# Moving the next unit's projections, gate and softplus to other slots of the first mixer phase

## The edit

In the front of the next unit, the gate's projection now comes before the convolution: ScalarE copies its raw result out of PSUM (`f_graw`) and applies the gate's SiLU later on the copy, in one block with the convolution's SiLU and with no `ratios` in between. W_x then waits for the convolution's SiLU instead of for the gate. In ScalarE's softplus the Relu part moves behind the decay of its slot, and the decay of the following slot stands between the Ln of softplus and those of the layer norms. Ratios run three slots ahead instead of two. The front of unit 1, which runs during unit 0, has its own table of slots (`AT_0`). The class columns of all 8 chunks are written by one copy at the start instead of by one per chunk. Two steps of the unit before (`t_h`, `t_cent`) stand one slot earlier. At the start of the expert layer, SyncE signals that the first experts' weights are ready before it waits for the first gathered tokens and issues the other weight loads. The counts in the semaphore waits and the order in the very first front follow from this and are cut here.

```diff
--- before.py
+++ after.py
-R_AHEAD = 2
+R_AHEAD = 3
...
-        LATE = 2
+        AT = {"xpad": 1, "graw": 2, "gate": 1, "conv": 2, "silu": 5, "dbl": 6, "xdbl": 6, "cent": 8, "dt": 7, "abs": 8,
+              "logs": 9, "sq": 10, "z": 11, "dx": 13, "suffix": 14}
+        AT_0 = {"xpad": 3, "graw": 8, "gate": None, "conv": 5, "silu": 10, "dbl": 10, "xdbl": 11, "cent": 12, "dt": 11, "abs": 12,
+                "logs": 13, "sq": 14, "z": 15, "dx": 15, "suffix": 15}
...
+        def slot(x, step):
+            return (AT_0 if x == 0 else AT)[step]
...
-                        if s == 11 + (LATE if x == 0 else 0) and x + 2 < UNITS:
+                        if s == 11 and x > 0 and x + 2 < UNITS:
                             norm_z(before, x + 2)
                         if s == 12 and x >= 2:
                             norm_z(behind, x - 2)
-                        if s == 13 and front is not None:
+                        if s == slot(x, "dx") and front is not None:
                             f_dx(front)
                         if s + B_AHEAD < STATES:
                             b_product(x, s + B_AHEAD)
-                        elif front is not None:
-                            b_product(front, s + B_AHEAD - STATES)
+                        elif front is not None and s >= slot(x, "dx"):
+                            for n in range(0 if s == slot(x, "dx") else s + B_AHEAD - STATES, s + B_AHEAD - STATES + 1):
+                                b_product(front, n)
+                        if s == slot(x, "z") and x == 0:
+                            norm_z(before, x + 2)
...
             def f_gate(f):
-                pe.wait_ge(s_xc, f * J + J)
+                pe.wait_ge(s_xpad, f + 1)
                 project_in(f, 1, s_gp)
 
             def f_conv(f):
-                pe.wait_ge(s_xpad, f + 1)
+                pe.wait_ge(s_gate, f * 2 + 1)
...
             def f_dbl(f):
-                pe.wait_ge(s_gate, f + 1)
+                pe.wait_ge(s_xc, f * J + J)
...
                             if x == 0:
                                 f_tok(6)
                                 f_tok(7)
+                                f_gate(front)
-                        if s == 1 + late and front is not None:
+                                f_gate(front)
+                        if s == slot(x, "gate") and front is not None:
+                            f_gate(front)
+                        if s == slot(x, "conv") and front is not None:
                             f_conv(front)
-                        if s == 4 + late and front is not None:
-                            f_gate(front)
-                        if s == 6 + late:
+                        if s == slot(x, "dbl"):
                             if front is not None:
                                 f_dbl(front)
                             if x + 3 < UNITS:
                                 f_mean(x + 3)
-                        if s == 7 + late and front is not None:
+                        if s == slot(x, "dt") and front is not None:
...
+            def f_graw(f):
+                act.wait_ge(s_gp, f + 1)
+                a(flat(gate[f % 2][:, :, :]), ps_3, ACT.Copy).then_inc(s_gate, 1)
+
+            def f_silu(f):
                 use_set("silu_and_others")
                 act.wait_ge(s_conv, f + 1)
                 for j in range(J):
                     a(xc[f % 2][:, j, :], ps_j(j), ACT.Silu, bias=b.col(V_CONVB, j)).then_inc(s_xc, 1)
-                between()
-                act.wait_ge(s_gp, f + 1)
-                a(flat(gate[f % 2][:, :, :]), ps_3, ACT.Silu).then_inc(s_gate, 1)
+                act.wait_ge(s_gate, f * 2 + 1)
+                a(gate[f % 2][:, :, :], gate[f % 2][:, :, :], ACT.Silu).then_inc(s_gate, 1)
                 use_set("exp_and_others")
...
                 act.wait_ge(s_dtp, f + 1)
                 for j in range(J):
                     a(ex[:, j, :], ps_j(j), ACT.Abs, bias=b.col(V_DTB, j)).then_inc(s_args, 1)
+                act.wait_ge(s_args, f * 2 * J + J)
+                a(ex[:, :, :], ex[:, :, :], ACT.Exp, scale=-1.0).then_inc(s_log1p, 1)
+
+            def f_relu(f):
                 for j in range(J):
                     a(delta[f % 2][:, j, :, 0:SEQ], imgs(ps_j(j)), ACT.Relu, bias=b.col(V_DTB, j)).then_inc(s_args, 1)
-                act.wait_ge(s_args, f * 2 * J + J)
-                a(ex[:, :, :], ex[:, :, :], ACT.Exp, scale=-1.0).then_inc(s_log1p, 1)
...
-            def logs(f, norms):
+            def logs(f, norms, between):
                 use_set("natural_log_exp_and_others")
                 if f is not None:
                     act.wait_ge(s_log1p, f * 2 + 1)
                     a(lnx[:, :], flat(ex[:, :, :]), ACT.Ln, bias=one[:, :]).then_inc(s_log1p, 1)
+                between()
...
-                    late = LATE if x == 0 else 0
-                    early = (6 + late, 7 + late)
                     for s in range(STATES):
-                        if front is not None:
-                            if s == 1 + late:
-                                f_xpad(front)
-                            if s == 4 + late:
-                                f_silu(front, lambda: [ratios(x, n) for n in early])
-                            if s == 6 + late:
-                                f_xdbl(front)
-                            if s == 8 + late:
-                                f_abs(front)
-                        if s == 9 + late:
-                            norms = [(before, x + 2)] if x + 2 < UNITS else []
-                            norms += [(behind, x - 2)] if x >= 2 else []
-                            if front is not None or norms:
-                                logs(front, norms)
-                        if s == 10 + late and x + 3 < UNITS:
+                        def next_decay():
+                            if s + 2 < STATES:
+                                decay(x, s + 2)
+                            elif front is not None:
+                                decay(front, s + 2 - STATES)
+
+                        norms = [(before, x + 2)] if x + 2 < UNITS else []
+                        norms += [(behind, x - 2)] if x >= 2 else []
+                        if s == slot(x, "sq") and x + 3 < UNITS:
                             norm_sq(before, x + 3)
                         if s == 15 and tail is not None:
                             norm_sq(behind, tail)
-                        if s + 2 < STATES:
-                            decay(x, s + 2)
-                        elif front is not None:
-                            decay(front, s + 2 - STATES)
+                        if front is not None:
+                            if s == slot(x, "xpad"):
+                                f_xpad(front)
+                            if s == slot(x, "graw"):
+                                f_graw(front)
+                            if s == slot(x, "silu"):
+                                f_silu(front)
+                            if s == slot(x, "xdbl"):
+                                f_xdbl(front)
+                            if s == slot(x, "abs"):
+                                f_abs(front)
+                        if s == slot(x, "logs") and (front is not None or norms):
+                            logs(front, norms, next_decay)
+                        else:
+                            next_decay()
+                        if s == slot(x, "abs") and front is not None:
+                            f_relu(front)
                         if s + R_AHEAD < STATES:
-                            if front is None or s + R_AHEAD not in early:
-                                ratios(x, s + R_AHEAD)
+                            ratios(x, s + R_AHEAD)
...
+            def class_columns():
+                h = h_all[:, :, :].rearrange("p m (i t) -> p m i t", t=SEQ)
+                v_.tensor_copy(h[:, :, :, 0:1],
+                               posb[:, :, 0:1].unsqueeze(2).broadcast_to([DP, DH, IMAGES, 1])).then_inc(s_tokh, 1)
+
             def tokens(c):
                 h = here(c).rearrange("p m (i t) -> p m i t", t=SEQ)
-                v_.tensor_copy(h[:, :, :, 0:1],
-                               posb[:, :, 0:1].unsqueeze(2).broadcast_to([DP, DH, CI, 1])).then_inc(s_tokh, 1)
                 for m in range(DH):
...
-                        if s == 8 + (LATE if x == 0 else 0) and x + 3 < UNITS:
+                        if s == slot(x, "cent") and x + 3 < UNITS:
                             f_cent(x + 3)
-                        if s == 14:
-                            if front is not None:
-                                f_suffix(front)
-                            if tail is not None:
-                                t_h(tail)
+                        if s == 13 and tail is not None:
+                            t_h(tail)
+                        if s == slot(x, "suffix") and front is not None:
+                            f_suffix(front)
+                        if s == 14 and tail is not None:
```

(57 more changed lines are left out.)

## What the kernel has to compute

```
out = concat([class_embed, patches @ W + b]) + position_embed            # h
xi, res = split(layernorm(h) @ W_in)
xc  = silu(causal_conv(xi, taps=4) + conv_b)
dt, B, C = split(xc @ W_x)
delta = softplus(dt @ W_dt + b_dt)          # relu(v) + log(1 + exp(-abs(v)))
A = -exp(A_log)
dA_cumsum = exp(reverse_cumsum(delta[1:] * A))
x_ss = cumsum(delta * xc * B * dA_cumsum) / (dA_cumsum + 1e-12)          # for each of 16 states
y = sum over states of x_ss * C + xc * Dp
h = h + (y * silu(res)) @ W_out
```

## Where the time went without the edit

| what | value |
|---|---|
| time, median of 3 runs | 2127.33 us (2126.84 to 2129.86) |
| profiled execution | 2129.77 us |
| its span | 2127.9 us |
| TensorE busy | 1736.7 us (82%) |
| VectorE busy | 1534.9 us (72%) |
| GpSimd busy | 1422.0 us (67%) |
| ScalarE busy | 1153.6 us (54%) |
| first mixer, 240 to 340 us: TensorE / VectorE / ScalarE / GpSimd busy | 72.54 / 81.12 / 77.22 / 75.31 us of 100 |
| first mixer, 540 to 640 us: the same | 67.63 / 82.76 / 73.22 / 78.59 us of 100 |
| expert layer, 960 to 1060 us: the same | 100.00 / 30.50 / 15.74 / 25.08 us of 100 |

### One profiled run, no edit

One profiled execution on the slowest core, in us unless ns is written; L12 is line 12 of the kernel. 1 busy time (PEld: TensorE's weight loads), 2 busy tenths in 40 slices (PEclk: granted clock), 3 DMA queues, 4 the chain that ended last, 5 costly groups with the idle time before them and its releaser, 6 DMA issues. The chain is left out here.

```text
span 2127.9 us, 22554 instructions
## 1 busy us (share of the span) xinstructions
PE 1736.7 (82%) x6576; PEld 1111.7 (52%) x6577; DVE 1534.9 (72%) x1466; ACT 1153.6 (54%) x2475; POOL 1422.0 (67%) x749
## 2 busy tenths in 40 slices
PE   8778658658665669999995788988888888888877
PEld 5445435435432457777774555555555555555535
DVE  2858878878879533333323599999999989998995
ACT  3468778777778111111111466666666666666640
POOL 0677877877878142222221499999999999998991
PEclk9889879889878779999997799999999999999998
DMA  4312112112111471000003222222222122222201
GB/s 140 120 69 81 36 58 96 40 58 95 41 65 36 113 214 53 24 26 24 24 24 119 92 93 93 93 92 92 92 92 89 66 87 92 92 92 92 92 35 35
DMA packets 48627, 163.03 MB, mean 77 GB/s; under 512 B 7309, under 2 KB 16664, under 8 KB 48568
## 3 DMA queue, kind: packets, MB, share of 16 engines
q1 hardware_dynamic: 44344, 153.66, 21.5%
q0 software_dynamic: 4224, 8.66, 1.4%
HBM read 151.60 MB, written 10.69 MB: 76 GB/s over the span
## 5 line engine op out<-in xcount | busy, mean ns | idle before, releaser
L407 POOL TENSOR_TENSOR c_val<-c_dx,c_rows 128x888 f32<-128x888 f32 x256 | 539.2, 2133 | 3.3 <-POOL c_dx L395 2.2
L486 PE MATMUL c_ps_y<-c_val,ident 128*128 128x444 f32 x1024 | 423.6, 560 | 22.3 <-DVE c_val L834 20.0
L829 DVE TENSOR_TENSOR_SCAN c_dec<-c_dec,c_val 128x888 f32<-128x888 f32 x192 | 385.1, 2006 | 57.3 <-ACT c_dec L730 49.3
L1649 DVE TENSOR_TENSOR_SCAN a_dec<-a_dec,a_val 128x888 f32<-128x888 f32 x128 | 257.4, 2011 | 92.7 <-ACT a_dec L1489 92.4
L486 PEld LDWEIGHTS c_ps_y<-c_val,ident 128*128 128x128 f32 x1024 | 198.7, 198 | 205.3 <-issue 161.1
L1152 POOL TENSOR_TENSOR a_val<-a_dx,a_rows 128x888 f32<-128x888 f32 x128 | 275.1, 2159 | 35.1 <-PE a_ps_y L1218 34.5
L1218 PE MATMUL a_ps_y<-a_val,a_half_id 128*128 128x444 f32 x512 | 241.5, 618 | 44.2 <-DVE a_val L1661 37.5
L1157 POOL TENSOR_TENSOR a_val<-a_val,a_rows 128x888 f32<-128x888 f32 x80 | 166.8, 2085 | 118.3 <-DVE a_val L1656 117.5
L412 POOL TENSOR_TENSOR c_val<-c_val,c_rows 128x888 f32<-128x888 f32 x64 | 182.8, 2856 | 62.6 <-DVE c_val L829 60.7
L834 DVE TENSOR_TENSOR c_val<-c_dec,c_rows 128x888 f32<-128x888 f32 x192 | 207.8, 1082 | 6.6
L2215 ACT ACTIVATE e_act_g<-e_ps_gu 128x384 f32<-128x384 f32 x88 | 43.1, 490 | 301.5 <-PE e_ps_gu L2161 301.5
(11 more groups left out here) (296 smaller groups left out, 3174.8 us busy)
## 6 DMA issues: line engine op xcount, KB each, us to landing
c_rows<-rows SPq DMA_DIRECT2D x128, 592.0 KB, 5.0
a_rows<-rows SPq DMA_DIRECT2D x64, 592.0 KB, 4.2
b_w_gate<-in_w_gate SPq DMA_DIRECT2D x8, 576.0 KB, 9.2
b_w_up<-in_w_up SPq DMA_DIRECT2D x8, 576.0 KB, 10.4
b_w_down<-in_w_down SPq DMA_DIRECT2D x8, 576.0 KB, 9.4
a_steps<-in_x SPq DMA_DIRECT2D x4, 864.0 KB, 4.5
a_work_gate<-in_x SPq DMA_DIRECT2D x4, 864.0 KB, 4.6
c_rows<-y_rows SPq DMA_DIRECT2D x4, 768.0 KB, 7.9
```

What stands on the lines that cost most here:

```text
L407: g.tensor_tensor(val[n % VALS][:, :, :], dx[x.buf][:, :, :], row(n, 0), ALU.mult).then_inc(s_val, 1)
L486: m = mm(ps_y[:, h, 0:YB], ident[:, :], v[:, h * YB:(h + 1) * YB], start=lead, stop=last)
L829: v_.tensor_tensor_scan(out, d, v, 0.0, ALU.mult, ALU.add).then_inc(s_scan, 1)
L1649: v_.tensor_tensor_scan(d, d, flat(val[n % VALS][:, :, :]), 0.0, ALU.mult, ALU.add).then_inc(s_scan, 1)
```

## A guess before measuring

No engine was taken as saturated: VectorE runs the states in order and stops when ScalarE's decay is late. Gains of 45 + 22 + 6 + 1 = 74 us, taken as about 68, gave 2059 us, between 2035 and 2088 us.

## On the chip

Change in run time: -2.8%.

The kernel after takes 2067.73 us (median of 4 runs, 2066.37 to 2075.2) beside 2128.6 us for the kernel before (4 runs, 2126.84 to 2133.37). The ratio is 0.9718, with a 95% interval of 0.9689 to 0.9746, so it is faster by about 60 us. The profiled execution took 2075.2 us with a span of 2073.4 us; it was the longest of the four.

A forecast was written before the change was run, and what follows sets the result against it.

The forecast's parts named there:

- 45 us in six whole units: Mixer units that prepare a successor: shorter SiLU block on ScalarE lets VectorE's slack cover it, 6 to 8 us a unit.
- 22 us in unit 0: Unit 0: later slots recover most of 22.4 us, the single class copy 8.12 us, the crowded end returns some; 22 us.
- 6 us at the first expert product: Start of the expert layer: TensorE's 7.0 us wait for SyncE should go, gaining 5 to 7 us.
- 1 us at the front: The very first front, ahead of the first scan: gains about 1 us.
- a discount: Whole sum: stalls removed at one block often reappear at the next, so 74 us was taken as about 68.
- the same work, only spread: ScalarE's softplus pieces in each front: splitting them leaves the work the same; no gain of their own was given.
- Later slots should recover most of the 22.4 us: Unit 0: later slots for unit 1's front recover most of VectorE's 22.4 us wait for one decay.
- off the path: ScalarE in each front: the added 0.91 us copy of the raw gate costs nothing while ScalarE has idle time.

## Review

### Why the prediction was right in its time and wrong in parts of its sum

The main cause of the gain is that VectorE, which sets the mixer's pace, stops less. Over the mixer (first scan to the last product with the gate) its idle time fell from 132.1 us (646.5 less 514.39 busy) to 87.5 us (588.4 less 500.87), and its busy time by 13.5 us, 10.3 us of them the four class copies that fell into this stretch (8.12 + 1.80 + 0.17 + 0.17). The end of the mixer came 60.3 us earlier, and the whole kernel went from 2128.6 to 2067.73 us. The largest single part is the least conspicuous line of the change: with the residual add and the centring of the previous unit put back one slot on VectorE, and nothing else, the mixer ended 23.3 us later and the kernel took 2093.47 us, or 0.9812 of the kernel before in place of 0.9718 (20 us).

The forecast was 2059 us within 2035 to 2088 us, from 45 us in six whole units, 22 us in unit 0, 6 us at the first expert product and 1 us at the front, less a discount. Point by point:

- **Six whole units, 45 us: mis-sized, and the reason given was about a third of it.** They gave 32.1 us (1.5 in unit 1, 6.1 in each of the other five). The forecast gave all of it to the shorter block of the two SiLUs on ScalarE. The stops behind that block did fall from 6.3 to 2.0 us a unit (mean of the last five of the six), but those behind the softplus blocks rose from 4.7 to 5.6 us, and with only the ratios put back between the two SiLUs, two slots ahead, a unit was just 2.1 us longer. What the forecast put at nothing is the end of the unit, where VectorE had waited 1.8 to 4.3 us for a layer norm's variance or for the router's logits. TensorE could compute neither while it stood, in its fixed order, at a mean that waited for VectorE's own residual add (17.38 us in one unit of before, 9.48 us in one of after). With that add and the centring one slot later again a unit was 3.2 us longer, of the 6.1 us that the whole change gave.
- **The softplus pieces are "the same work, only spread": nearly right.** The stops behind them were no shorter after than before (5.6 beside 4.7 us on average). With softplus in one piece again they were 6.0 us, a unit was 1.3 us longer and the mixer ended 8.1 us later, a difference that the whole times (2074.21 beside 2067.73 us, with ratios to the kernel before of 0.9726 and 0.9718) do not resolve.
- **Unit 0, 22 us: the number held (22.0), the shares did not.** "Later slots should recover most of the 22.4 us" failed. With unit 1's front near its old slots, VectorE did stall, for 11.5 us, but unit 0 grew by only 4.5 us and unit 1 shrank by 3.9 us: the crowded end that the late slots make (stops of 5.0 and 5.1 us) takes back nearly all. The mixer's end moved by 4.0 us, which is hardly more than the differences of up to 2.6 us in one stretch between two kernels with the same mixer. The class columns in one copy were worth more: written per chunk again they cost 9.8 us in unit 0. The remaining 8 us or so of the 22 were not run by themselves. In the trace of before ScalarE waits 3.10 us for the gate's projection inside unit 0's SiLU block, with 3.25 us of ratios beside it. With the ratios put back into that block unit 0 stayed at 84.5 us, so they are not the source as long as the other parts stand; that leaves the early gate as the likely one, argued and not shown.
- **The last unit** was not in the sum at all, since it prepares no successor. It gained 4.0 us, and with the residual add late again it lost 4.1 us.
- **The first front, 1 us.** The first scan came 2.2 us earlier, but in a kernel with the same code up to there it came 1.9 us later again, so this gain is not to be told from nothing.
- **SyncE's early signals, 5 to 7 us at the first expert product: right.** With the signals late again the first product came 6.3 us later.
- **The added copy of the raw gate is "off the path": nearly so, and not run by itself.** ScalarE's busy time in the mixer grew by 7.1 us and still left it idle for about 100 of 588.4 us, and the units got shorter. In unit 1, though, ScalarE waited 3.08 us for the gate's projection ahead of that copy, and VectorE stopped for 0.72 us at the decay behind it.
- **Given back behind the mixer, which the forecast did not have.** In the profiled run the routing stage took longer: from the last gate product to its last mapping product 69.6 us at a granted clock of 0.64, beside 62.0 us at 0.81. These 7.6 us took more than the 6.3 us won at the first expert product. Kernels that share the routing code had it either way (23.7 to 28.9 us for the same 128 mapping products), so no one part of the change decides it; what does stays open. Those with the shorter 128 products still took 64.6 to 65.3 us for the whole stretch, which stays open too. From the first expert product to the end the profiled execution took another 4.6 us more than the one of before (1350.5 beside 1345.9 us), where the six kernels with parts put back took 1344.2 to 1349.9 us, four of them at most 1345.5 us. That execution was the longest of its four by 6.8 us, so this part is likely its own and not the change's.

That the total came so near (2059 beside 2067.73 us) is in part luck: an overestimate of 13 us in the whole units was met by 4 us in the last unit that was not counted and by a discount of 6 us, and the largest part of what was won in the whole units came from a step that the forecast did not name.

### What to carry to other kernels

Where engines run fixed programs, look for circles of waits: an engine that waits for a second one's late step may itself have delayed that step, and moving its own small instructions one slot up was worth more here (23.3 us) than the new place of the ratios (12.8 us) or of the softplus pieces (8.1 us). A stall read off a trace can be more than its removal brings, where the next block takes part of it back: 3.1 us more of stall behind the SiLU block cost 2.1 us a unit, and a stall of 11.5 us in unit 0 made that unit 4.5 us longer and the next one 3.9 us shorter. Small VectorE copies within SBUF belong where GpSimd is idle: one early copy for all chunks took 0.27 us, where the eight before had taken 12.8 us together. Stretches of single executions compare only so far: two kernels with the same mixer differed by 1.9 us at the first scan and by 2.6 us over five units.

### What the runs showed of the hardware

A VectorE copy of 96x16 f32 within SBUF took 0.17 us where GpSimd was idle and 8.15 us where it met GpSimd in a row of four products of 2.1 us each: it ended only when the row did. So the copy waited for more than the instruction that was running. The product with the ratio just ahead of it, also beside GpSimd's work, took its usual 1.08 us. The Trainium skill, SBUF — State Buffer, section "Who interferes with whom", says that a VectorE copy in a two-port mode and GpSimd exclude each other, and that the one that issued first keeps the shared ports for its whole instruction. The trace agrees that the copy ended only when GpSimd's row did, though no run shows in which mode the copy ran; here the copy, at 66.90 us, was behind GpSimd's start at 66.88 us, and three further GpSimd instructions went ahead of it.

The granted clock of one and the same stage differs between the profiled executions: 0.64 in the routing stage after and 0.81 before. Its matmuls of 128x88 had a median of 421 ns in one and 275 ns in the other; four of the eight kernels had the shorter median and four the longer, and the 128 of them took about 24 us in the first four and 29 us in the others.
